# The NNMF's first eight steps: the ratio's high part ahead of the deviation, the first half's product ahead of the norm

### What does this kernel compute?

```python
x_norm = layernorm_cf(x, ln1_w, ln1_b)          # mean and variance over the channels
x = relu(x_norm); x = x / (x.sum(axis=1) + EPS)
h = full(1 / 48)
for i in range(25):
    recon = conv_transpose2d(h, w, groups=4)
    ratio = x / (recon + EPS)
    h = h * conv2d(ratio, w, groups=4)
    h = h / (h.sum(axis=1) + EPS)
...                                             # x + h, then MLP, attention, feed-forward
```

### What was edited?

ScalarE's block that makes the ratio's high part moves, within its step, ahead of the block that computes the deviation. In steps where no deviation is computed this changes nothing. VectorE's product of the factor's first half with the convolution's first half moves, in steps before step 8, from the end of its step to the place ahead of the norm; in later steps it stays at the end.

```diff
@@ ScalarE
             def step(st):
+                if (task := st.task(LAG_CONV)) is not None:
+                    n, turn, q = task
+                    act.wait_ge(ratio_halo[n % 2], 32 * (IMAGES // 2 * turn + n // 2) + 32)
+                    for k in range(2):
+                        if st.task(LAG_CONV + 1) is not None:
+                            act.wait_ge(S["update_ready"], 2 * st.task(LAG_CONV + 1)[2] + k + 1)
+                        act.activation(inner_half(ratio_hi, k), rows_of(half(ratio[:, n % 2], k)), ACT.Copy)\
+                            .then_inc(S["ratio_hi_ready"], 1)
                 if (n := st.first(AHEAD_STD)) is not None:
 
                     act.wait_ge(var_ready, n + 1)
...
                     act.activation(std0_sq, std0, ACT.Square).then_inc(std0_step, 1)
-                if (task := st.task(LAG_CONV)) is not None:
-                    n, turn, q = task
-                    act.wait_ge(ratio_halo[n % 2], 32 * (IMAGES // 2 * turn + n // 2) + 32)
-                    for k in range(2):
-                        if st.task(LAG_CONV + 1) is not None:
-                            act.wait_ge(S["update_ready"], 2 * st.task(LAG_CONV + 1)[2] + k + 1)
-                        act.activation(inner_half(ratio_hi, k), rows_of(half(ratio[:, n % 2], k)), ACT.Copy)\
-                            .then_inc(S["ratio_hi_ready"], 1)
                 if (n := st.first(AHEAD_REC)) is not None:
@@ VectorE
+            def first_half_updated(st):
+                if (task := st.task(LAG_CONV)) is not None:
+                    n, _, q = task
+                    dve.wait_ge(S["update_ready"], 2 * q + 1)
+                    dve.tensor_tensor(half(h[0:CORE, n], 0), bank_half(UPDATE, 0), half(h[0:CORE, n], 0), ALU.mult)\
+                        .then_inc(S["first_u_ready"], 1)
+
             def step(st):
+                early = st.turns is None and st.s < IMAGES
...
                     inverse_times_x(st, 1)
+                if early:
+                    first_half_updated(st)
                 if (task := st.task(LAG_SUM)) is not None:
                     n, _, q = task
                     dve.wait_ge(S["sinv_ready"], q + 1)
...
                     dve.tensor_tensor(h[0:CORE, n], over_groups(sums), h[0:CORE, n], ALU.mult).then_inc(S["h_ready"], 1)
-                if (task := st.task(LAG_CONV)) is not None:
-                    n, _, q = task
-                    dve.wait_ge(S["update_ready"], 2 * q + 1)
-                    dve.tensor_tensor(half(h[0:CORE, n], 0), bank_half(UPDATE, 0), half(h[0:CORE, n], 0), ALU.mult)\
-                        .then_inc(S["first_u_ready"], 1)
+                if not early:
+                    first_half_updated(st)
```

### What did one profiled run look like?

How to read it: one execution, slowest core, us unless ns; L and a number is a source line. 1 busy time by engine, 2 the same in 40 slices (tenths; PEclk the granted TensorE clock), 3 DMA queues, 4 the chain that set the end, 5 groups by cost and what they waited for, 6 DMA issues and landing times. The chain is left out here.

```text
span 3314.3 us, 48382 instructions
## 1 busy us (share of the span) xinstructions
PE 3162.8 (95%) x16286; PEld 2622.4 (79%) x16286; DVE 2785.5 (84%) x3432; ACT 2178.6 (66%) x3018; POOL 1772.8 (53%) x1194
## 2 busy tenths in 40 slices
PE   6899999999999999999999999999999998598887
PEld 3678888888888888888888888888888887355553
DVE  4689989999999988999999998999999998457766
ACT  4556666666666666666666666666666665588885
POOL 4455555555555555555555555555555554343331
PEclk9899999999999999999999999999999999799998
DMA  6011111111111111111111111111111112411101
GB/s 125 12 20 20 20 19 19 19 19 19 19 20 19 20 19 19 19 19 19 19 19 20 19 20 19 19 19 19 19 19 20 19 23 56 68 30 22 23 15 30
DMA packets 99122, 80.80 MB, mean 24 GB/s; under 512 B 43702, under 2 KB 98302, under 8 KB 99070
## 3 DMA queue, kind: packets, MB, share of 16 engines
q1 hardware_dynamic: 90814, 79.77, 15.3%
q10 hardware_dynamic: 8256, 0.38, 0.2%
HBM read 19.85 MB, written 14.49 MB: 10 GB/s over the span
## 5 line engine op out<-in xcount | busy, mean ns | idle before, releaser
L312 POOL TENSOR_TENSOR ratio_lo<-ratio,ratio_hi 120x784 fp32r<-120x784 f32 x400 | 690.8, 1748 | 702.0 <-ACT ratio_hi L505 702.0
L327 POOL TENSOR_TENSOR h_lo<-h,h_hi 120x784 fp32r<-120x784 f32 x384 | 659.5, 1736 | 447.1 <-ACT h_hi L546 447.1
L108 PE MATMUL banks<-ratio_hi,taps_hi 120*96 120x392 f32 x2400 | 837.1, 349 | 24.1 <-DVE group_sum L622 11.4
L108 PE MATMUL banks<-ratio_lo,taps_hi 120*96 120x392 f32 x2400 | 834.8, 348 | 0.0
L108 PE MATMUL banks<-ratio_hi,taps_lo 120*96 120x392 f32 x2400 | 833.1, 347 | 0.0
L108 PE MATMUL banks<-h_hi,taps_hi 120*96 120x392 f32 x2316 | 801.3, 346 | 0.0
L108 PE MATMUL banks<-h_lo,taps_hi 120*96 120x392 f32 x2316 | 800.7, 346 | 0.0
L108 PE MATMUL banks<-h_hi,taps_lo 120*96 120x392 f32 x2316 | 797.2, 344 | 0.0
L505 ACT ACTIVATE ratio_hi<-ratio 120x784 fp32r<-120x784 f32 x400 | 322.2, 853 | 712.8 <-DMA ratio<-ratio 708.5
L591 DVE SCALAR_TENSOR_TENSOR banks<-banks,rinv 96x784 f32<-96x784 f32 x384 | 375.8, 979 | 160.7 <-ACT rinv L486 160.7
L108 PEld LDWEIGHTS banks<-ratio_hi,taps_hi 120*96 120x96 f32 x2400 | 389.5, 162 | 78.9 <-issue 28.5
(11 more groups left out here) (186 smaller groups left out, 3733.9 us busy)
## 6 DMA issues: line engine op xcount, KB each, us to landing
ratio<-ratio SPq DMA_DIRECT2D x400, 63.0 KB
h<-h SPq DMA_DIRECT2D x384, 63.0 KB
xn<-x_scratch SPq DMA_DIRECT2D x32, 147.0 KB
h_scratch<-h SPq DMA_DIRECT2D x64, 73.5 KB
h_in<-h_scratch SPq DMA_DIRECT2D x16, 294.0 KB, 5.9
out<-result SPq DMA_DIRECT2D x16, 294.0 KB, 3.9
x_in<-in_x SPq DMA_DIRECT2D x16, 168.0 KB, 5.1
x_scratch<-in_x SPq DMA_DIRECT2D x8, 294.0 KB, 6.5
```

The source lines that it names most:

```text
L108: last = pe.matmul(out, T[taps][:, kind, t, :], v[:, g * BLOCKS:(g + 1) * BLOCKS, at:at + SIDE], start=(n == 0), stop=(n == 3 * TAPS - 1))
L312: pool.tensor_tensor(inner_half(ratio_lo, k), rows_of(half(ratio[:, n % 2], k)), inner_half(ratio_hi, k).bitcast(F32), ALU.subtract).then_ ...
L327: pool.tensor_tensor(inner_half(h_lo, k), rows_of(half(h[:, n], k)), inner_half(h_hi, k).bitcast(F32), ALU.subtract).then_inc(S["h_lo_read ...
```

### What were the times without the change?

| | before |
|---|---|
| median of the runs | 3312.93 us (3310.03 to 3317.21) |
| profiled execution, its own time | 3316.03 us |
| its span in the profile | 3314.3 us, mean granted clock 0.982 |
| busy: TensorE / VectorE / ScalarE / GpSimd | 95% / 84% / 66% / 53% |
| 80 to 184 us, TensorE's granted clock by stretches of 15 us | 0.89, 0.89, 0.84, 0.93, 0.77, 1.00, 0.79 (the last of 14 us) |
| 199 to 259 us, the same | 1.00 in each |
| TensorE's first matmul of the mean, steps 1 to 4 | 69.87, 90.90, 110.18, 130.60 |
| TensorE's first matmul of the variance in step 5, which has no mean | 151.06 |
| TensorE's idle time just ahead of the convolution, steps 1 to 7 | 1.89, 2.69, 2.69, 2.69, 2.65, 2.06, 4.70 us |

### What was expected?

No single engine's work was taken to bound the changed steps; VectorE and ScalarE's circle would remain, the later loop being matmul-bound. Gains of 12 and 4 us, 16 us together, led to 3297 us, between 3290 and 3306.

### Did it help?

About level: a run takes 0.44% less time than it did.

| | before | after |
|---|---|---|
| median of the runs | 3314.29 us (3310.03 to 3317.21, 5 runs) | 3299.19 us (3298.31 to 3299.59, 5 runs) |
| ratio | | 0.9956, interval 0.9944 to 0.9968 |
| profiled execution, its own time | 3316.03 us | 3299.59 us |
| its span, mean granted clock | 3314.3 us, 0.982 | 3297.9 us, 0.985 |
| start of the first transposed convolution (step 8) | 193.17 us | 175.56 us |

The kernel is 15.1 us faster. In the profiled pair step 8 begins 17.6 us earlier, GpSimd's last low part of a sum is 17.1 us earlier (2816.7 to 2799.6), and the span is 16.4 us shorter: nearly all that the first steps gained is kept to the end. The profiled execution of the kernel before was 1.7 us slower than its median, that of the kernel after 0.4, which is why 16.4 and 15.1 differ.

The account below looks back on a forecast made before the run.

Parts of the forecast that it names:

- the idle time cost twice: Step three: TensorE starts the convolution 2.69 us late, then the first half's 18 matmuls take 5.96 us at the lower clock.
- What would limit the step next: Third step: VectorE and ScalarE's own circle, 16.0 us, with TensorE's work of about 15 us at full clock fitting inside.
- Steps two to four were to give 12 us: The steps of 19.28, 20.42 and 20.46 us fall to about 16 each: 12 us.
- Steps one, five, six and seven were to give 4 us: TensorE idles 1.89, 2.65, 2.06 and 4.70 us ahead of the convolution there; 4 us of that is taken.
- the loop gives nothing back: The matmul-bound loop behind the first steps starts 16 us earlier and gives none of it back.

### Why was the prediction right in its time, and where its terms were off?

Forecast were 3297 us, 16 us below the 3312.9 of the first three runs of the kernel before; measured were 3299.2, 15.1 us below the 3314.3 of all five (ratio 0.9956, interval 0.9944 to 0.9968).

**The main cause** is that TensorE no longer waits in the first steps for a high part that ScalarE made late: that move alone gave 10.2 us. In the kernel before, ScalarE made the ratio's high part behind the deviation, which had to wait for TensorE's variance sums; GpSimd's low part came later still, and TensorE stood idle for 2.69 us ahead of the convolution in each of steps two to four. The profile names no releaser of these three waits; that the low part ended them is read from the times (the convolution began 2.66 us behind the start of GpSimd's low parts in each of the three: 99.00 and 101.66, 118.28 and 120.94, 138.70 and 141.36) and from the move itself. Making the high part ahead of the deviation, alone, took the kernel from 3313.2 to 3303.0 us (interval of the ratio 0.9952 to 0.9977). Moving VectorE's product ahead of the norm, alone, took it to 3311.4, 1.8 us less, with an interval from 6.0 us less to 0.3 more. Alone the two sum to 12.0 us; that they give more together, 15.1, is clear in the traces of steps three and four but lies within the scatter of the times. In steps three and four the product gives something only where the high part is ready in time. VectorE's circle, its way from one centring to the next with all that it waits for, shows it:

| step three, one centring to the next | us |
|---|---|
| before | 20.42 |
| VectorE's product moved, alone | 20.40 |
| nothing moved, TensorE's idle time filled with matmuls whose results are not used | 17.78 |
| ScalarE's high part moved, alone | 16.58 |
| both moved | 15.70 |

In steps five to seven the product gives its share either way: from the norm's product with the factor to the next group sum VectorE takes 4.87 us with the first half's product between them, and 3.98 without it, in the kernel with both moves and in the one with the product's move alone.

The Trainium skill says on its page "PSUM — Partial Sum Buffer", section "Engine vs sequencer instructions", that the queues of ScalarE, VectorE and GpSimd are strictly first in, first out. The traces agree on ScalarE: before, step three's high part began at 117.36 us, right behind the deviation's last instruction (from 116.92 us); after, it runs right behind the previous step's exponential (103.15 us), and GpSimd's waits for it in the first steps shrank from 48.3 us in all (80 to 192 us) to 3.5 (66 to 184 us).

**That the idle time cost twice** was forecast and held. Before, the 18 matmuls of the convolution's first half took 4.86, 5.96 and 5.96 us in steps two to four, at the lower of the two clock levels for most or all of it; after, 3.35 or 3.36. A second trace shows the same: with VectorE's product moved alone, and the high part as late, they took 5.94, 5.96 and 5.96 us. With the wait left as it was and only the idleness filled with extra matmuls, the halves were at 3.35 to 3.37 us as well, and the kernel took 3305.3 us, 7.8 less than before. So of the 4.72 us by which VectorE's circle in step three shrank, the clock accounts for 2.64, and by the next lines of the table the earlier high part beyond that for 1.20 and the product for 0.88. On the page "TensorE: Matmul & The Clock Gate", section "What's actually happening", the Trainium skill puts it so: "the default state is throttled, and activity releases the throttle"; the filled idle time agrees, with a granted clock of 1.00 from 85 to 160 us where the kernel before had 0.77 to 0.97.

**What would limit the step next** was forecast as VectorE's own circle through ScalarE's ReLU and logarithm, at 16.0 us, with TensorE's work of about 15 us inside it. It measured 15.70 us; TensorE waits for the group sum, 0.29 us in step three and 0.62 in step four. That the circle binds shows in the product: left at the end of the step it made the circle 0.88 us longer.

**The terms that were mis-sized.** Steps two to four were to give 12 us, and gave 14.2 counted on TensorE (4.41, 5.05 and 4.77), since step two, bound by TensorE, came down to 14.87 us and steps three and four to 15.4 and 15.7, where 16 had been put for each. Steps one, five, six and seven were to give 4 us of the time for which TensorE is idle ahead of the convolution. In the same count they gave 3.5, nearly all of it (3.33) in step one; in steps five to seven 1.35 us of idle time went, 1.19 came back in the first halves, and 0.13 was gained.

For steps five to seven the term had the wrong source, TensorE's idle time. Those steps waited on VectorE. In steps six and seven no deviation is made, so the early high part has no place there; TensorE waits for VectorE's group sum, behind the norm. Step five's first half took 3.36 us before, at the full clock, and 4.84 after, but this cost nothing: with the idle time ahead of it filled its half took 3.34 us, and step six's convolution still began 20.98 us behind step five's variance (20.99 in the kernel after). Counted on VectorE, steps five to seven gained 3.16 us (42.12 to 38.96 from step four's norm product to step seven's), of which 2.7 are the product that no longer stands between the norm and the group sum; the forecast had counted the product only inside steps two to four. Step seven's clock does count: with the idle time ahead of its half filled as well, the half took 3.35 us instead of 4.84, and step eight started 1.6 us earlier, counted from step one's variance. That the forecast came within 1 us of the measured gain is therefore in part luck.

**That the loop gives nothing back** was nearly so. Step eight began 17.6 us earlier in the profiled pair, the last low part of the channel sum 17.1 us, and the end came 16.4 us earlier; between the medians lie 15.1 us, as the profiled execution of the kernel before was 1.7 us above its median and that of the kernel after 0.4. The kernel before scatters over 7 us from run to run and the kernel after over 1.3; where the 1.2 us between the start of step eight and the end went was not tried.

### What carries over to other kernels?

Where engines work through a step in program order, look at what stands ahead of an operand that is ready early: here a conversion whose input had long landed stood behind a block that waited for TensorE, and TensorE then waited for the conversion. Price the idle time of TensorE by what the matmuls behind it then cost, too: matmuls with unused results in the idle time measure that part by itself, without touching the order. And size each step's new length from the engine that will bind it next: once the starved operand was early, VectorE's circle of 15.7 us was the limit, and taking the product out of it gave 0.9 us per step in steps three and four, where it gave nothing with the high part late. Count a gain on the engine that binds: TensorE, which runs ahead and then waits, showed 0.13 us for steps five to seven, VectorE 3.16.

### What had not been expected of the hardware

The clock after idle time did not follow from the idle time's length alone. Ahead of step one's mean, 2.53 us of idleness were followed by 8 records of 5.54 us in the kernel after, and 2.50 us by the same at 2.87 us in the kernel with ScalarE's move alone:

```profile
69.95 5.54 PE L347 MATMUL banks<-xn,ones_row 96*96 96x392 f32 x8 [2.53 <-DMA xn<-x_scratch]
```

```profile
69.82 2.87 PE L347 MATMUL banks<-xn,ones_row 96*96 96x392 f32 x8 [2.50 <-DMA xn<-x_scratch]
```

Likewise the half behind 2.65 us stayed at the full clock in step five before, and the one behind 1.56 us fell in step five after. What decides it is not shown here. The difference in step one's mean alone moves the start of step eight by 2.7 us between these two executions, which is why starts were also counted from step one's variance.

A second effect lay partly on the path. VectorE's second step of the channel sum's reciprocal, which reads two operands from SBUF, took 1.28 us in step two before, where GpSimd was at the low part of the sum (103.21 to 104.25 us), and 0.56 after, when GpSimd was idle. GpSimd's two low parts of the ratio in step two took 4.28 us before, where they began inside VectorE's product of x and the inverse (98.20 to 99.98 us, both inputs in SBUF), and 3.38 after. The lines of VectorE, before and after, then those of GpSimd:

```profile
103.40 1.28 DVE L655 SCALAR_TENSOR_TENSOR ln_scalars<-ln_scalars 96x392 f32<-96x392 f32 x1
```

```profile
100.15 0.56 DVE L663 SCALAR_TENSOR_TENSOR ln_scalars<-ln_scalars 96x392 f32<-96x392 f32 x1
```

```profile
99.00 4.28 POOL L312 TENSOR_TENSOR ratio_lo<-ratio,ratio_hi 120x784 fp32r<-120x784 f32 x2 [10.58 <-ACT ratio_hi L505]
```

```profile
88.07 3.38 POOL L312 TENSOR_TENSOR ratio_lo<-ratio,ratio_hi 120x784 fp32r<-120x784 f32 x2
```

The Trainium skill's page "SBUF — State Buffer", section "Who interferes with whom", has VectorE and GpSimd share one pair of ports under an exclusive lock, and an instruction of VectorE with two inputs in SBUF contends there with an instruction of GpSimd that reads SBUF; these durations agree with that. VectorE's longer instruction delayed nothing in step two: VectorE waited 3.59 us for ScalarE right behind. GpSimd's did: the convolution began 2.66 us behind the start of the low parts in steps two to four, and 1.86 in step one, where the two parts took 3.40 us since VectorE's product (77.15 to 78.93) was over before them. An estimate from these rows is that the overlap cost about 0.8 of each 2.69 us of TensorE's idle time; no run took it away by itself.
